# Value matmuls of two key chunks in one run, in every second slot of an attention phase

## The chip, the cores and the metric

The kernel runs on one core of a Trainium2 chip. The metric is the device time of one launch in microseconds (us). The engines are TensorE (PE in the profile, its weight loads PEld), VectorE (DVE), ScalarE (ACT), GpSimd (POOL) and SyncE (SP, which issues most DMAs). TensorE writes its products into PSUM, from where ScalarE and VectorE read them.

## The reference: what is computed

The input `x` is 16 batches of 512 tokens of 128 numbers. Four stages follow one another, each `x + f(layernorm(x))`: attention "a", a mixture of experts, attention "b", the same mixture of experts.

```python
scores = einsum('bhqd,bhkd->bhqk', q * scale, k)      # 16 heads of 8 numbers
scores = scores + position_bias * 8.0                 # in attention a only
attn = softmax(scores, axis=-1)
ctx_out = einsum('bhqk,bhkd->bhqd', attn, v)          # the value products
y = ctx_out.transpose(0, 2, 1, 3).reshape(B, S, N_EMBD) @ Wo + bo
```

The mixture of experts takes the best two of eight experts for each token. The change touches the value products of both attentions and nothing else.

## The kernel before

Both attentions are built by one function, `attention_phase`; their tiles are called `aa_...` and `ab_...`. It works batch by batch, and a batch has 16 slots, one for each head. In slot h of the step of batch s TensorE does for four chunks `c` of 128 tokens:

- line 510, called a below: the scores of 128 queries against 512 keys for batch s+1, which only serve to find each row's maximum. VectorE takes the maxima of two chunks at a time (line 750). The PSUM tile `a_ps` has room for two such pairs, and line 509 lets TensorE begin a pair when the pair before the last has been read.
- line 518, called b: the transposed scores of batch s, with the maximum already subtracted by extra rows. ScalarE takes their exponential into `probs` (line 589). `b_ps` has two halves, and line 517 lets TensorE write a half when its last exponential has been taken.

So the stream is a, b, a, b (called a pair below, as it feeds one reduction of VectorE), twice in a slot. The value products (line 494) multiply a chunk of the exponentials with the values. The four heads of a group of four slots stand side by side in the columns of the array (`o_ps[32 * j: ...]`, 9 columns each), so four of these matmuls belong together. A matmul of float32 is carried out in two passes, which is why the trace shows eight for four. A group's products are made during the next group: its four chunks one in each slot, the first at the end of its slot (c = 3), the others in the middle (c = 1). When the fourth is done ScalarE copies `o_ps` out (line 573), four slots after the group's own last exponential.

At the end of most slots stands one use of the single PSUM tile `spare` (`SPARE_USES`, with its uses by slot): transposes of the normalised input (xT), of the heads and of the output (outT), the projections q, k, v and y, and the transposes of the maxima. Each begins when the one before it has been read (`spare_free`). ScalarE and VectorE have their readings and other small work at fixed places between exponentials and reductions (`SCALAR_SIDE`, `VECTOR_SIDE`: slot, tile or pair, what). In attention a GpSimd multiplies each head's exponentials by a table for the position bias (lines 625 and 627). Each engine executes its instructions in the order in which they are written; steps 1 to 12 are a hardware loop of two steps a turn.

Of the kernel before, what the change touches and what calls it, by code (L numbers as in the profile page):

```python
# [14 lines left out]
TILES = SEQ // P  # L15
HEADS, HEAD_DIM = 16, 8
GROUPS, GROUP = 4, 4
# [44 lines left out]
def wait(eng, sem, value):  # L62

    if isinstance(value, int) and value <= 0:
        return
    eng.wait_ge(sem, value)
# [177 lines left out]
def attention_phase(nc, sems, tag, x_sb, mv_all, rstd, ident, w_dram, rel_bias):  # L244
# [4 lines left out]
    with ExitStack() as ctx:  # L249
# [42 lines left out]
        with nc.Block() as block:  # L292
            @block.sync
            def _(sp):
                for i, n in enumerate(("wq", "wk", "wv", "wo")):
                    dst = w_sb[:, i, :]
                    if len(w_dram[n].shape) == 3:
                        dst = dst.rearrange("p (h d) -> p h d", d=HEAD_DIM)
                    sp.dma_start(dst, w_dram[n]).then_inc(weights_loaded, 16)
                for i, n in enumerate(("bq", "bk")):  # L300
                    sp.dma_start(qk_bias[:, i:i + 1], w_dram[n]).then_inc(weights_loaded, 16)
                bv_dst = bv_rows[:]
                if len(w_dram["bv"].shape) == 3:
                    bv_dst = bv_dst.rearrange("p (h d) -> p h d", d=HEAD_DIM)
                sp.dma_start(bv_dst, w_dram["bv"]).then_inc(weights_loaded, 16)
                sp.dma_start(bo_rows[:], w_dram["bo"]).then_inc(weights_loaded, 16)
                sp.wait_ge(weights_loaded, 16 * 8)
# [66 lines left out]
        with nc.Block() as block:  # L374
# [49 lines left out]
            @block.tensor  # L424
            def _(pe):
                def use_spare(st, what):

                    wait(pe, spare_free, st.at(lambda s: spare_index(what)(s) - 1))

                def transposes(out, src, rows):  # L430
                    for t in range(TILES):
                        last = nc.tensor.transpose(out[0:rows, t * P:(t + 1) * P], src(t), ident[:])
                    return last

                def spare_use(st, what, par):
                    if what in ("max_lo", "max_hi"):

                        if what == "max_lo":
                            pe.wait_ge(max_taken, st.at(lambda s: PAIRS * (s + 1) + PAIRS // 2))
                            src = row_max[:, 0:half * TILES]  # L440
                        else:
                            pe.wait_ge(max_taken, st.at(lambda s: PAIRS * (s + 1)))
                            src = row_max[:, half * TILES:HEADS * TILES]
                        use_spare(st, what)
                        last = nc.tensor.transpose(spare[0:half * TILES, 0:P], src, ident[:])
                    elif what == "xT":
                        pe.wait_ge(x_normed, st.at(lambda s: s + 3))
                        use_spare(st, what)
                        last = transposes(spare, lambda t: x_norm[:, t, :], P)
                    elif what in ("q", "k", "v"):  # L450

                        use_spare(st, what)
                        if what == "v":
                            for t in range(TILES):
                                last = nc.tensor.matmul(spare[:, t * P:(t + 1) * P], x_normT[:, t * P:(t + 1) * P],
                                                        w_sb[:, 2, :], start=True, stop=True)
                        else:
                            last = nc.tensor.matmul(spare[:], w_sb[:, "qk".index(what), :], x_normT[:],
                                                    start=True, stop=True)
                    elif what[:-1] == "heads":  # L460
                        g = int(what[-1])
                        batch_of = (lambda s: s - 1) if g >= 2 else (lambda s: s)
                        pe.wait_ge(heads_kept, st.at(lambda s: GROUPS * batch_of(s) + g + 1))
                        use_spare(st, what)
                        last = transposes(spare, lambda t: heads_raw[g % 2][:, t * P:(t + 1) * P], P)
                    elif what == "outT":

                        use_spare(st, what)
                        last = transposes(spare, lambda t: heads_out[:, t, :], P)
                    elif what == "y":  # L470

                        use_spare(st, what)
                        for t in range(TILES):
                            last = nc.tensor.matmul(spare[:, t * P:(t + 1) * P], heads_outT[:, t * P:(t + 1) * P],
                                                    w_sb[:, 3, :], start=True, stop=True)
                    last.then_inc(spare_full, 1)

                def value_products(st, par, on, slot):

                    g, c = slot // GROUP - 1, slot % GROUP  # L480
                    if not (on("B") if g >= 0 else on("tail")):
                        return
                    g, lag, which = (g, 0, par) if g >= 0 else (GROUPS - 1, 1, 1 - par)
                    if c == 0:
                        if biased:
                            pe.wait_ge(band_done, st.at(lambda s: HEADS * (s - lag) + GROUP * (g + 1)))
                        else:
                            pe.wait_ge(exp_done, st.at(lambda s: TILES * (HEADS * (s - lag) + GROUP * (g + 1))))
                        pe.wait_ge(v_ready, st.at(lambda s: s - lag + 1))

                        wait(pe, heads_kept, st.at(lambda s: GROUPS * (s - lag) + g))
                    for j in range(GROUP):
                        h = GROUP * g + j
                        last = nc.tensor.matmul(o_ps[32 * j:32 * j + V_COLS, :], v_aug[which][:, c, h, :],  # L494
                                                probs[:, h % (2 * GROUP), c, :],
                                                start=(c == 0), stop=(c == TILES - 1))
                    last.then_inc(pv_done, 1)

                def step(st, par, on):
                    for slot in range(SLOTS):  # L500
                        if on("A") and slot % half == 0:
                            pe.wait_ge(stack_loaded[slot // half], st.at(lambda s: 16 * per_half * (s + 2)))
                        if on("B") and slot % half == 0:
                            pe.wait_ge(max_stored[slot // half], st.at(lambda s: 16 * PARTS * (s + 1)))
                        for c in range(TILES):
                            if on("A"):
                                if c % 2 == 0:

                                    wait(pe, max_taken, st.at(lambda s: PAIRS * (s + 1) + 2 * slot + c // 2 - 1))
                                last = nc.tensor.matmul(a_ps[:, c, :],  # L510
                                                        q_stack[1 - par][0:A_ROWS, slot, c * P:(c + 1) * P],
                                                        k_stack[1 - par][0:A_ROWS, slot, :], start=True, stop=True)
                                if c % 2 == 1:
                                    last.then_inc(a_full, 1)
                            if on("B"):

                                wait(pe, exp_done, st.at(lambda s: HEADS * TILES * s + TILES * slot + c - 1))
                                nc.tensor.matmul(b_ps[:, c % 2, :],  # L518
                                                 k_stack[par][0:B_ROWS, slot, c * P:(c + 1) * P],
                                                 q_stack[par][0:B_ROWS, slot, :],  # L520
                                                 start=True, stop=True).then_inc(b_full, 1)

                            if c == (TILES - 1 if slot % GROUP == 0 else 1):
                                value_products(st, par, on, slot)
                        for at, what, stage in SPARE_USES:
                            if at == slot and on(stage):
                                spare_use(st, what, par)

                steps(pe, step)

            @block.scalar
# [1040 lines left out]
```

## Time and profile before

| | us |
|---|---|
| runs: median of 3 (lowest to highest) | 3073.25 (3068.41 to 3075.96) |
| profiled execution: span, first to last instruction | 3065.2 |
| busy in it: TensorE | 2544.0 (83%) |
| busy in it: VectorE | 1969.0 (64%) |
| busy in it: ScalarE | 1729.2 (56%) |
| busy in it: GpSimd | 1144.2 (37%) |

The profiled execution is known by its span alone; what lies around the span makes up some of the 8.05 us by which the median of the runs stands above it. The busy time of TensorE includes the time that a matmul needs to run through the array, in which the next is already running: how much room it has is read from the distance between starts. The granted clock is the share of full speed (2.4 GHz) at which the clock gate let TensorE run; 0.5 is its lower level (1.2 GHz).

### The profile page before, as it was taken

What the parts mean: (1) busy time and instruction counts of PE and PEld (TensorE: products, weight loads), DVE (VectorE), ACT (ScalarE), POOL (GpSimd) and SP (SyncE); (2) the same over time, 40 slices, a digit from 0 to 9 for tenths busy, and PEclk for the clock granted to TensorE, in tenths of its full rate; (3) what the DMA queues carried; (4) which work ended last, traced back from release to release, by engine and by line L of the source; (5) the groups of instructions that cost most, each with busy time, mean ns of one, the idle gap of its engine ahead of it and who ended that gap; (6) DMA issues with size and microseconds to landing.
All of it is one profiled execution on the core that took longest, in us unless ns stands there. A gap on an engine that the chain in (4) does not pass through costs nothing. (4 is left out here: it accounts for less than half of the span.)

```text
span 3065.2 us, 56977 instructions
## 1 busy us (share of the span) xinstructions
PE 2544.0 (83%) x15144; PEld 1266.7 (41%) x15145; DVE 1969.0 (64%) x3815; ACT 1729.2 (56%) x3979; POOL 1144.2 (37%) x1180
## 2 busy tenths in 40 slices
PE   1499999999999865899806999999999997499983
PEld 0123223323333254888701333333333324488872
DVE  3588788888798453233376887787788864432244
ACT  0167667667677623565502767777667774165651
POOL 2156556556555527470751100100001000665246
PEclk9899999999999967999956999999999997599996
DMA  7221111221121022231313121221221202133234
GB/s 188 74 58 61 51 58 47 63 58 47 54 57 53 2 74 81 88 110 57 100 35 83 56 63 51 61 60 48 65 58 49 63 17 62 56 103 96 76 85 116
DMA packets 251546, 205.59 MB, mean 67 GB/s; under 512 B 45200, under 2 KB 230640, under 8 KB 251376
## 3 DMA queue, kind: packets, MB, share of 16 engines
q1 hardware_dynamic: 235008, 170.35, 19.8%
q0 software_dynamic: 16384, 33.59, 3.5%
q14 instruction: 106, 0.87, 0.1%
q8 instruction: 48, 0.79, 0.1%
HBM read 128.23 MB, written 73.62 MB: 66 GB/s over the span
## 5 line engine op out<-in xcount | busy, mean ns | idle before, releaser
L750 DVE TENSOR_REDUCE ab_row_max<-ab_a_ps 128x2 f32<-128x1024 f32 x512 | 619.6, 1218 | 170.8 <-PE ab_a_ps L510 165.9
L589 ACT ACTIVATE aa_probs<-aa_b_ps 128x512 f32<-128x512 f32 x1024 | 558.2, 598 | 301.5 <-PE aa_b_ps L518 298.6
L750 DVE TENSOR_REDUCE aa_row_max<-aa_a_ps 128x2 f32<-128x1024 f32 x512 | 616.5, 1214 | 135.8 <-PE aa_a_ps L510 115.1
L589 ACT ACTIVATE ab_probs<-ab_b_ps 128x512 f32<-128x512 f32 x1024 | 557.9, 598 | 258.3 <-PE ab_b_ps L518 255.4
L625 POOL TENSOR_TENSOR aa_probs<-aa_probs,aa_band 128x576 f32<-128x576 f32 x256 | 360.3, 1407 | 404.8 <-ACT aa_probs L589 404.6
L1293 ACT ACTIVATE f_hiddenT<-f_up_ps,f_small_cols 128x128 f32<-128x128 f32 x1192 | 340.9, 368 | 226.5 <-PE f_down_ps L1248 214.1
L510 PE MATMUL aa_a_ps<-aa_k_stack,aa_q_stack 96*128 96x512 bf16 x1024 | 403.9, 401 | 54.0 <-DVE aa_row_max L750 39.0
L518 PE MATMUL ab_b_ps<-ab_q_stack,ab_k_stack 99*128 99x512 bf16 x1024 | 394.6, 388 | 32.9 <-ACT ab_probs L589 28.6
L510 PE MATMUL ab_a_ps<-ab_k_stack,ab_q_stack 96*128 96x512 bf16 x1024 | 399.6, 397 | 23.9 <-DMA ab_q_stack<-ab_parts_q 14.3
L518 PE MATMUL aa_b_ps<-aa_q_stack,aa_k_stack 99*128 99x512 bf16 x1024 | 396.7, 390 | 17.6 <-ACT aa_probs L589 13.4
L1239 PE MATMUL f_up_ps<-f_xsT,f_w_now 128*128 128x128 f32 x2384 | 339.2, 287 | 25.3 <-DVE f_w_now L1439 22.9
L1168 POOL DMA_INDIRECT f_row_space<-results_dram,f_slot_of x256 | 245.9, 961 | 301.3 <-DMA results_dram<-f_ys 224.8
L1239 PEld LDWEIGHTS f_up_ps<-f_xsT,f_w_now 128*128 128x128 f32 x2384 | 301.0, 198 | 43.9 <-issue 28.6
L1248 PE MATMUL f_down_ps<-f_w,f_hiddenT 128*128 x2384 | 315.2, 276 | 3.6 <-ACT f_hiddenT L1293 3.6
L1150 POOL DMA_INDIRECT sorted_dram<-f_row_space,f_slot_of x256 | 251.4, 982 | 147.5 <-issue 77.4
L1248 PEld LDWEIGHTS f_down_ps<-f_w,f_hiddenT 128*128 128x128 f32 x2384 | 290.2, 192 | 4.7 <-issue 4.7
L1445 DVE TENSOR_TENSOR f_ys<-f_down_ps,f_b_rows 128x128 f32<-128x128 f32 x298 | 86.3, 290 | 311.1 <-PE f_down_ps L1248 310.5
L494 PE MATMUL aa_o_ps<-aa_probs,aa_v_aug 128*9 128x512 f32 x2048 | 275.5, 612 | 6.4 <-POOL aa_probs L627 4.1
L494 PE MATMUL ab_o_ps<-ab_probs,ab_v_aug 128*9 128x512 f32 x2048 | 273.6, 608 | 1.5 <-ACT ab_heads_raw L573 1.5
L1439 DVE COPY f_w_now<-f_w 128x512 f32 x298 | 133.2, 449 | 196.2 <-issue 98.3
L604 POOL TENSOR_TENSOR ab_rest<-ab_proj,ab_q_parts 128x512 f32<-128x512 f32 x16 | 18.5, 1157 | 632.5 <-ACT ab_q_parts L538 632.5
L510 PEld LDWEIGHTS aa_a_ps<-aa_k_stack,aa_q_stack 96*128 96x128 bf16 x1024 | 100.1, 100 | 322.8 <-issue 143.1
(235 smaller groups left out, 2450.3 us busy)
## 6 DMA issues: line engine op xcount, KB each, us to landing
f_xs<-sorted_dram SPq DMA_DIRECT2D x298, 64.0 KB
results_dram<-f_ys SPq DMA_DIRECT2D x298, 64.0 KB
aa_k_stack<-aa_parts_k SPq DMA_DIRECT2D x96, 192.0 KB
aa_q_stack<-aa_parts_q SPq DMA_DIRECT2D x288, 64.0 KB
ab_k_stack<-ab_parts_k SPq DMA_DIRECT2D x96, 192.0 KB
ab_q_stack<-ab_parts_q SPq DMA_DIRECT2D x288, 64.0 KB
f_w<-in_L_ffn_w SPq DMA_DIRECT2D x32, 256.0 KB, 6.1
aa_parts_q<-aa_q_parts SPq DMA_DIRECT2D x16, 384.0 KB, 2.3
```

What stands on the lines that cost most here:

```text
L494: last = nc.tensor.matmul(o_ps[32 * j:32 * j + V_COLS, :], v_aug[which][:, c, h, :], probs[:, h % (2 * GROUP), c, :], start=(c == 0), stop ...
L510: last = nc.tensor.matmul(a_ps[:, c, :], q_stack[1 - par][0:A_ROWS, slot, c * P:(c + 1) * P], k_stack[1 - par][0:A_ROWS, slot, :], start=T ...
L518: nc.tensor.matmul(b_ps[:, c % 2, :], k_stack[par][0:B_ROWS, slot, c * P:(c + 1) * P], q_stack[par][0:B_ROWS, slot, :], start=True, stop=T ...
L589: nc.scalar.activation(probs[:, slot % (2 * GROUP), c, :], b_ps[:, c % 2, :], ACT.Exp).then_inc(exp_done, 1)
L625: nc.gpsimd.tensor_tensor(first, first, table, ALU.mult)
L750: nc.vector.reduce_max(row_max[:, TILES * slot + 2 * i:TILES * slot + 2 * i + 2], a_ps[:, 2 * i:2 * i + 2, :], AX.X).then_inc(max_taken, 1)
L1150: nc.gpsimd.indirect_dma_start(out=xs_dram[c % 2], in_=x_norm[:, CHUNK_START[c] + t, :], in_offset=None, out_offset=bass.IndirectOffsetOnA ...
L1168: nc.gpsimd.indirect_dma_start(out=result(c, i, t), out_offset=None, in_=ys_dram[c % 2], in_offset=bass.IndirectOffsetOnAxis(ap=slots(c, i ...
L1239: last = nc.tensor.matmul(up_ps[:, parity, span], w1_now[:, parity, span], xsT[:, parity, :], start=True, stop=True)
L1248: last = nc.tensor.matmul(down_ps[:, parity, 0:EMBD], hiddenT[:, parity, f * P:(f + 1) * P], w2_sb[:, bass.ds(e, 1), f, :].rearrange("p o ...
L1293: last = nc.scalar.activation(hiddenT[:, parity, span], up_ps[:, parity, span], ACT.Relu, bias=b1_cols[:, bass.ds(e, 1), f])
L1439: nc.vector.tensor_copy(w1_now[:, parity, :], w1_sb[:, bass.ds(e, 1), :].rearrange("p o n -> p (o n)")).then_inc(w1_ready, 1)
```

## The change

`value_products` is given the chunk. It is no longer called in every slot but in every odd one, after the first pair, and there for two chunks: 0 and 1 in the second slot of a group of four, 2 and 3 in the fourth.

```diff
-                def value_products(st, par, on, slot):
+                def value_products(st, par, on, slot, c):
 
-                    g, c = slot // GROUP - 1, slot % GROUP
+                    g = slot // GROUP - 1
...
-                            if c == (TILES - 1 if slot % GROUP == 0 else 1):
-                                value_products(st, par, on, slot)
+                            if slot % 2 == 1 and c == 1:
+                                for chunk in range(slot % GROUP - 1, slot % GROUP + 1):
+                                    value_products(st, par, on, slot, chunk)
```

The first place is on TensorE in attention b, from the end of slot 8's b to the use of `spare` for the maxima at the end of slot 9, a slot that keeps its value products (L494). Before:

```order
L510 MATMUL ab_a_ps<-ab_k_stack,ab_q_stack 128x512
L518 MATMUL ab_b_ps<-ab_q_stack,ab_k_stack 128x512
L494 MATMUL ab_o_ps<-ab_probs,ab_v_aug 9x512 x4
L510 MATMUL ab_a_ps<-ab_k_stack,ab_q_stack 128x512
L518 MATMUL ab_b_ps<-ab_q_stack,ab_k_stack 128x512
L510 MATMUL ab_a_ps<-ab_k_stack,ab_q_stack 128x512
L518 MATMUL ab_b_ps<-ab_q_stack,ab_k_stack 128x512
L445 MATMUL ab_spare<-ident,ab_row_max 32x128
```

The same rows of slot 9 on TensorE after the change:

```order
L510 MATMUL ab_a_ps<-ab_k_stack,ab_q_stack 128x512
L518 MATMUL ab_b_ps<-ab_q_stack,ab_k_stack 128x512
L494 MATMUL ab_o_ps<-ab_probs,ab_v_aug 9x512 x8
L510 MATMUL ab_a_ps<-ab_k_stack,ab_q_stack 128x512
L518 MATMUL ab_b_ps<-ab_q_stack,ab_k_stack 128x512
L510 MATMUL ab_a_ps<-ab_k_stack,ab_q_stack 128x512
L518 MATMUL ab_b_ps<-ab_q_stack,ab_k_stack 128x512
L445 MATMUL ab_spare<-ident,ab_row_max 32x128
```

The run has the chunk of slot 8 in it as well and stands where the run of four stood. The second place is TensorE's slot 10, between that use of `spare` for the maxima and the projection y (L474). Before:

```order
L445 MATMUL ab_spare<-ident,ab_row_max 32x128
L510 MATMUL ab_a_ps<-ab_k_stack,ab_q_stack 128x512
L518 MATMUL ab_b_ps<-ab_q_stack,ab_k_stack 128x512
L510 MATMUL ab_a_ps<-ab_k_stack,ab_q_stack 128x512
L518 MATMUL ab_b_ps<-ab_q_stack,ab_k_stack 128x512
L494 MATMUL ab_o_ps<-ab_probs,ab_v_aug 9x512 x4
L510 MATMUL ab_a_ps<-ab_k_stack,ab_q_stack 128x512
L518 MATMUL ab_b_ps<-ab_q_stack,ab_k_stack 128x512
L510 MATMUL ab_a_ps<-ab_k_stack,ab_q_stack 128x512
L518 MATMUL ab_b_ps<-ab_q_stack,ab_k_stack 128x512
L474 MATMUL ab_spare<-ab_w,ab_heads_outT 128x128 x4
```

Slot 10 on TensorE after the change:

```order
L445 MATMUL ab_spare<-ident,ab_row_max 32x128
L510 MATMUL ab_a_ps<-ab_k_stack,ab_q_stack 128x512
L518 MATMUL ab_b_ps<-ab_q_stack,ab_k_stack 128x512
L510 MATMUL ab_a_ps<-ab_k_stack,ab_q_stack 128x512
L518 MATMUL ab_b_ps<-ab_q_stack,ab_k_stack 128x512
L510 MATMUL ab_a_ps<-ab_k_stack,ab_q_stack 128x512
L518 MATMUL ab_b_ps<-ab_q_stack,ab_k_stack 128x512
L510 MATMUL ab_a_ps<-ab_k_stack,ab_q_stack 128x512
L518 MATMUL ab_b_ps<-ab_q_stack,ab_k_stack 128x512
L474 MATMUL ab_spare<-ab_w,ab_heads_outT 128x128 x4
```

The two pairs of an even slot now follow each other with nothing between them. The order on the other engines is unchanged.

## Rows read from the trace of the kernel before

**Rows 1.** Both attentions: us, busy time (x instructions) of each engine, granted clock, DMA.

```profile
160.00:1080.00 920.00, 864.56 (x4690) 280.66 (x4694) 744.68 (x1021) 637.84 (x1200) 529.33 (x568) 0.97 0.18 50
...
1674.00:2562.00 888.00, 854.53 (x4683) 278.00 (x4681) 682.96 (x1021) 637.08 (x1198) 64.98 (x56) 0.98 0.18 51
```

**Rows 2.** Timeline, slot 2: start, duration, engine, line, op [idle before <-releaser].

```profile
1900.63 0.60 PE L432 MATMUL ab_spare<-ident,ab_x_norm 128*128 128x128 f32 x4
1901.07 0.38 PE L510 MATMUL ab_a_ps<-ab_k_stack,ab_q_stack 96*128 96x512 bf16 x1
...
1901.72 0.38 PE L518 MATMUL ab_b_ps<-ab_q_stack,ab_k_stack 99*128 99x512 bf16 x1
1902.03 1.05 PE L494 MATMUL ab_o_ps<-ab_probs,ab_v_aug 128*9 128x512 f32 x8
1903.01 0.39 PE L510 MATMUL ab_a_ps<-ab_k_stack,ab_q_stack 96*128 96x512 bf16 x1
```

**Rows 3.** Timeline, PE, the last step of attention b, with value products alone.

```profile
2563.28 3.62 PE L494 MATMUL ab_o_ps<-ab_probs,ab_v_aug 128*9 128x512 f32 x32 [1.53 <-ACT ab_heads_raw L573]
2566.84 0.33 PE L432 MATMUL ab_spare<-ident,ab_heads_raw 128*128 128x128 f32 x1
```

**Rows 4.** Timeline, slots 11 and 12: three pairs between two runs.

```profile
2162.22 0.39 PE L510 MATMUL ab_a_ps<-ab_k_stack,ab_q_stack 96*128 96x512 bf16 x1
...
2162.45 0.38 PE L518 MATMUL ab_b_ps<-ab_q_stack,ab_k_stack 99*128 99x512 bf16 x1
...
2162.87 1.09 ACT L589 ACTIVATE ab_probs<-ab_b_ps 128x512 f32<-128x512 f32 x2 [0.87 <-PE ab_b_ps L518]
...
2163.09 1.23 DVE L750 TENSOR_REDUCE ab_row_max<-ab_a_ps 128x2 f32<-128x1024 f32 x1 [0.54 <-PE ab_a_ps L510]
...
2163.52 0.39 PE L518 MATMUL ab_b_ps<-ab_q_stack,ab_k_stack 99*128 99x512 bf16 x1
...
2164.37 0.39 PE L510 MATMUL ab_a_ps<-ab_k_stack,ab_q_stack 96*128 96x512 bf16 x1
...
2165.48 0.39 PE L518 MATMUL ab_b_ps<-ab_q_stack,ab_k_stack 99*128 99x512 bf16 x1
2165.80 1.05 PE L494 MATMUL ab_o_ps<-ab_probs,ab_v_aug 128*9 128x512 f32 x8
```

**Rows 5.** Timeline, slots 9 and 10, around the projection y.

```profile
2157.43 0.27 DVE L655 TENSOR_SCALAR ab_max_parts<-ab_spare 32x128 bf16<-32x128 f32 x1
...
2157.62 1.20 DVE L750 TENSOR_REDUCE ab_row_max<-ab_a_ps 128x2 f32<-128x1024 f32 x1
...
2158.76 0.27 DVE L659 SCALAR_TENSOR_TENSOR ab_max_rest<-ab_spare,ab_max_parts 32x128 f32<-32x128 f32 x1
...
2159.39 1.05 PE L474 MATMUL ab_spare<-ab_w,ab_heads_outT 128*128 128x128 f32 x8
2160.28 0.38 PE L510 MATMUL ab_a_ps<-ab_k_stack,ab_q_stack 96*128 96x512 bf16 x1
```

**Rows 6.** Groups by line, one batch of b: busy us, mean ns | idle before.

```profile
L718 DVE BATCH_NORM_STATS2 ab_stats<-x_sb 128x6 f32 x4 | 0.9, 278 | 0.0
...
L554 ACT ACTIVATE ab_proj<-ab_spare,ab_qk_bias 128x512 f32<-128x512 f32 x2 | 1.4, 692 | 0.0
...
L548 ACT COPY ab_x_normT<-ab_spare 128x512 f32<-128x512 f32 x1 | 0.6, 592 | 0.0
```

**Rows 7.** Timeline, attention a, slots 0 and 1: inside a loop turn, then across its end.

```profile
628.29 0.39 PE L510 MATMUL aa_a_ps<-aa_k_stack,aa_q_stack 96*128 96x512 bf16 x1 [1.21 <-DVE aa_row_max L750]
...
683.39 1.23 DVE L750 TENSOR_REDUCE aa_row_max<-aa_a_ps 128x2 f32<-128x1024 f32 x1 [3.71 <-issue]
...
684.67 0.61 PE L510 MATMUL aa_a_ps<-aa_k_stack,aa_q_stack 96*128 96x512 bf16 x1 [3.31 <-DVE aa_row_max L750]
...
686.49 1.90 PE L494 MATMUL aa_o_ps<-aa_probs,aa_v_aug 128*9 128x512 f32 x8
```

**Rows 8.** Windows: the stretch across that loop end.

```profile
682.00:690.30 8.30, 5.57 (x17) 1.50 (x18) 4.96 (x8) 1.79 (x3) 0.61 (x2) 0.59 0.35 84
```

## The prediction, written before the changed kernel ran

> **What bounds the kernel now.** The windows by stage come first: the two attentions take 920 and 888 us of 3065.2, and in them TensorE is busy for 94% and 96%, VectorE for 81% and 77%, ScalarE for 69% and 72% [rows 1]. The reader is to see that TensorE sets the pace, but that the two engines that empty PSUM have only a fifth to a third of their time left. Everything else in the kernel is untouched. Then the timeline of a slot: score matmuls start 0.22 us apart (1901.07 to 1901.72 is three steps), so a pair (a, b, a, b) is 0.875 us of TensorE. From the last b to the value products it is 0.31 us, and from there to the next a 0.98 us [rows 2]. A run of four thus costs 0.31 + 0.98 - 0.22 = 1.07 us.
>
> Last, a stretch with three pairs and no run between them [rows 4]. It gives the latencies of the buffers. A b starts at 2162.45 and its exponential at 2162.87: 0.42 later. Two exponentials take 1.09, so they start 0.49 apart and one lasts 0.60. The b that uses the same half again starts at 2163.52, which is 0.65 after that exponential's start. The reduction at 2163.09 frees its pair for the a at 2164.37, 1.28 after its start; it starts 0.42 after the pair's second a (0.86 after the first), and the next piece of VectorE's work can start 1.14 after it, from 2157.62 to 2158.76 [rows 5]. So PSUM is emptied more slowly than TensorE fills it: 0.49 for an exponential against a b every 0.44, 1.14 for a reduction against a pair every 0.875. Each pair after the first of an unbroken stretch waits. Two pairs end at 2.00 and not 1.75: the second pair's b stand at 0.64 + 0.65 = 1.29 and 1.13 + 0.65 = 1.79. Three end, with the copies and additions that stand there, at 2165.48 + 0.22 - 2162.22 = 3.48 and not 2.63. A run of value products is what lets ScalarE and VectorE catch up, since it needs neither.
>
> **What the change saves.** In the last step of attention b four chunks follow each other: 3.56 us from the first to the next instruction [rows 3], against 0.98 for one. A further chunk costs (3.56 - 0.98) / 3 = 0.86. A run of eight is then 0.31 + 0.98 + 0.86 - 0.22 = 1.93 instead of 2 x 1.07 = 2.14: 0.21 saved, 8 times a batch, 1.7 us a batch. Both halves of this have rows, so its bounds are close. The cost lies in the switch between matmuls over the whole array and matmuls in a quarter of its columns. The Trainium skill (TensorEngine Tiling (Array Packing), Key Properties) says that changing the tiling mode, other than changing the tile, drains TensorE; the trace agrees, with those 0.21 us; by that rule alone the kernel would be faster.
>
> **What the change costs.** The pairs now come in fours, split only by the uses of `spare` at the ends of the slots; those are the same before and after. I take a batch from run to run, with T = 0 at the first pair that is followed by another without a break, and count how long TensorE waits (before, after):
>
> - Slots 13 to 15 (0.26, 0.99). Pairs one and two end at 2.00. The third's a waits for the first reduction, 0.86 + 1.28 = 2.14, and its b for exponentials; it ends at 3.08 and not 2.63: 0.45. The transpose of the heads, 0.44 as the one of x [rows 2], brings 3.52. The fourth pair needs the second reduction, and that now stands behind the layernorm statistics, 0.8 [rows 6]: 0.86 + 1.14 + 0.8 = 2.79, plus 1.28 is 4.07. Wait 0.55.
> - Slots 9 to 11 (0.15, 0.90). The three pairs with the short transpose wait 0.35. Then y waits for `spare`, which VectorE frees with line 659, behind two reductions and line 655: reductions at 0.86 and 2.18, line 659 from 3.31 to 3.58, y at 3.63 and not 3.08. Before, the run of slot 10 hid this: line 659 was over at 2159.03 and y began at 2159.39 [rows 5].
> - Slots 3 to 5 (0.25, 0.62) and 5 to 7 (0, 0.62). The two adjacent pairs lose 0.25. The transpose of the heads then waits until ScalarE has read q or k out of `spare`: exponentials at 0.64 and 1.13, the copy from 1.63 to 2.32 [rows 6], so 2.37 and not 2.00.
> - Slots 1 to 3 (0.15, 0.75). ScalarE's copy of xT, 0.59 [rows 6], starts at 1.63, the next exponentials at 2.12 and 2.61; the last pair's b, due at 2.33, waits until 2.77, its second 0.06 more: 0.25 + 0.44 + 0.06.
> - Slots 7 to 9 (0.25, 0.48). The same with a shorter chain, as outT gives 0.44.
> - Slots 11 to 13 (0.86, 0.86): the stretch of rows 4 is the same, only what follows it moves.
> - Slots 15 to 1 (0.86, 1.00): a fourth pair waits 0.09 for slot 0's first reduction and 0.05 for its b.
>
> The sum is 2.78 before and 6.22 after: 3.44 us more waiting a batch, less 1.7 saved, is 1.7 us longer. The steps of a batch of which some stages are absent (the first and the last two) I count as two whole ones, so 15 batches and 25 us in each attention.
>
> In attention a GpSimd and VectorE hinder each other, and slots 0 and 1 are paced by VectorE already (1.21 us of waiting for it [rows 7]); there the saving and the loss both go into that wait, about 0. At the ends of the loop's turns, five in each attention, VectorE comes back late (3.71 of issue) and TensorE waits for it in slot 1 (3.31 left over) [rows 7]. Before, slot 0's run lay in that wait; now its chunk lies behind it: 0.86 us, and about 1.65 at the lower clock, where a run is 1.90 long and not 1.05 [rows 2, 7]; the granted clock is 0.59 over that stretch [rows 8]. That is 8 us in attention a. In attention b the stall stands ahead of slot 0's run in either order: 0.
>
> Removed waits: TensorE's for `heads_kept` and for GpSimd's last head come a slot later and can only shrink. ScalarE's copy of the heads still follows a run that ends before the next group. No DMA moves. Sum: 25 + 25 + 8 = 58 us on the profiled span of 3065.2, which is 3123; the median of the runs stands 8 above that span, so 3131. The uncertain term is the waiting. Its bounds: 0 more (ScalarE and VectorE keep up after all), which gives 1.7 x 30 = 51 us faster; and 3.44 plus what a clock that falls more often takes, below.
>
> The Trainium skill (TensorEngine Tiling, PSUM Bottleneck) says that tiling speeds up TensorE but not the emptying of PSUM, which may become the bound. The trace agrees for this kernel (0.49 against 0.44, 1.14 against 0.875); by that rule the saving buys nothing.
>
> **Rivals.**
>
> - The drain decides. The 0.21 us comes back 256 times, and the waits are taken up by the slack of ScalarE and VectorE (28% and 23% of attention b). For it: the averages of rows 1. Against: rows 4, where with the same averages TensorE waits 0.86 us in 3.48. It would need the added waits to stay under 1.7 us a batch; with none at all the time is 3073 - 51 = 3022.
> - The two cancel: half of the waits that I count are not there (some copies done earlier, or a reduction a little shorter): 3073 within 9 us. The condition is 1.7 us of waiting too much in my walk; against it, the walk's 3.48 for the three pairs is what rows 4 show.
> - The clock. The longer pauses at the ten loop ends make TensorE run at 1.2 GHz for longer than before. It already does so there (0.59 over 8.3 us [rows 8], thus 0.82 x 8.3 = 6.8 us at the lower level, 3.4 us lost). Half as much again each time is 1.7 x 10 = 17 us: 3148.
> - The change doesn't do what it says: the second chunk, which adds onto the same `o_ps` rows, is held until the first is written. Rows 3 show 0.86 a chunk for exactly that, so hardly: 3138.
>
> **How the numbers follow.** 68% for 3131, 12% for the clock, 2% for held chunks, 9% each for the cancelling and for the drain. The likeliest's own range is 3110 to 3150 (half a us a batch either way, and the loop ends). To leave out no more than the cancelling and the drain the range is 3090 to 3155, its upper end a little above the clock's case. Differences under 0.3% (9 us) can't be told from none. Faster by more: 9%. Same: the cancelling, 8%. Slower: 83%.
>
> **What would show it.** Right: runs of sixteen passes, 1.9 us long; the period of a full batch in attention b 1.7 us longer; the largest new waits of TensorE in slot 15 on line 750's result, ahead of y (line 474) and ahead of the transposes after q and k; more idle time of ScalarE and VectorE before lines 589 and 750, in pieces of about 1.5 us during the runs. Wrong: waits there that are unchanged, a run of eight that is not near 1.93 us, or a difference that lies at the loop ends alone.

## The result: 51 us slower, and the profile after

| | before | after |
|---|---|---|
| median, us (lowest to highest) | 3074.22 (3068.41 to 3075.96) | 3125.47 (3121.33 to 3127.39) |
| ratio | 1 | 1.0183, 95% interval 1.0164 to 1.0203 |
| span of the profiled execution, us | 3065.2 | 3119.6 |
| TensorE's first to last instruction in attention a, us | 1034.8 | 1057.5 |
| the same in attention b, us | 965.7 | 996.2 |
| a full batch of attention b, run to run, us | 54.47 | 56.23 |

The forecast was 3131, with 3090 to 3155 as its range. The span grew by 54.4 us: 22.7 in attention a, 30.6 in attention b, and about 1 in all the rest.

The timeline of TensorE in attention b shows the new run (start, duration, engine, line, operation, then any idle time and its releaser):

```profile
1949.74 1.91 PE L494 MATMUL ab_o_ps<-ab_probs,ab_v_aug 128*9 128x512 f32 x16
1951.58 0.39 PE L510 MATMUL ab_a_ps<-ab_k_stack,ab_q_stack 96*128 96x512 bf16 x1
```

Sixteen passes and not eight, 1.84 from the run's start to the next a; with the 0.31 ahead of it and the 0.22 of a plain step, as in [rows 2], that is a cost of 1.93 us. The saving is there to the hundredth. So is the run's smaller busy time: line 494 in attention b fell from 273.6 to 252.9 us. The windows of the two attentions, which answer to [rows 1] (us busy, and instructions, of TensorE, its weight loads, VectorE, ScalarE and GpSimd, then granted clock and DMA), show where the rest went:

```profile
160.00:1100.00 940.00, 867.55 (x4682) 289.65 (x4680) 733.12 (x1021) 632.54 (x1200) 527.25 (x566) 0.97 0.17 48
1697.00:2615.00 918.00, 864.53 (x4683) 289.51 (x4681) 677.16 (x1021) 632.54 (x1198) 64.86 (x56) 0.98 0.17 50
```

VectorE and ScalarE are busy for less of attention b than before, 74% and 69%, with the same work. They didn't become the bound by their sums. They wait longer, and are late afterwards. The page's costliest groups (busy us, mean ns | idle before, and what ended it) and the waits (us in total, times, longest) say the same from both sides:

```profile
L751 DVE TENSOR_REDUCE ab_row_max<-ab_a_ps 128x2 f32<-128x1024 f32 x512 | 617.1, 1215 | 209.1 <-PE ab_a_ps L510 201.3
L590 ACT ACTIVATE ab_probs<-ab_b_ps 128x512 f32<-128x512 f32 x1024 | 558.9, 601 | 292.4 <-PE ab_b_ps L518 289.0
...
L494 PE MATMUL ab_o_ps<-ab_probs,ab_v_aug 128*9 128x512 f32 x2048 | 252.9, 613 | 1.5 <-ACT ab_heads_raw L574 1.5
...
PEld ab_b_ps L518 <- ACT ab_probs L590: 226.2, 526, 4.0
PEld ab_a_ps L510 <- DVE ab_row_max L751: 145.2, 229, 2.0
```

Before, the reduction and the exponential (lines 750 and 589 there) had 170.8 and 258.3 us of idle time ahead of them, and TensorE's two waits were 173.5 and 56.0 us. Both sides wait more: the emptying engines during the long runs, TensorE in the long stretches between.

Two of those stretches (a stretch runs from the run of value products of one slot to that of another), in the timeline of all engines. Slots 13 to 15 first:

```profile
2153.90 0.86 DVE L719 BATCH_NORM_STATS2 ab_stats<-x_sb 128x6 f32 x4
...
2154.68 1.21 DVE L751 TENSOR_REDUCE ab_row_max<-ab_a_ps 128x2 f32<-128x1024 f32 x1
...
2154.98 0.60 PE L432 MATMUL ab_spare<-ident,ab_heads_raw 128*128 128x128 f32 x4
...
2155.94 0.39 PE L510 MATMUL ab_a_ps<-ab_k_stack,ab_q_stack 96*128 96x512 bf16 x1 [0.36 <-DVE ab_row_max L751]
...
2156.91 1.90 PE L494 MATMUL ab_o_ps<-ab_probs,ab_v_aug 128*9 128x512 f32 x16
...
2158.75 0.39 PE L510 MATMUL ab_a_ps<-ab_k_stack,ab_q_stack 96*128 96x512 bf16 x1
...
2159.39 1.08 ACT L590 ACTIVATE ab_probs<-ab_b_ps 128x512 f32<-128x512 f32 x2 [1.73 <-PE ab_b_ps L518]
...
2159.61 1.23 DVE L751 TENSOR_REDUCE ab_row_max<-ab_a_ps 128x2 f32<-128x1024 f32 x1 [0.90 <-PE ab_a_ps L510]
```

The layernorm statistics take VectorE from 2153.90; the reduction behind them starts at 2154.68, and the a that needs its half of PSUM comes at 2155.94, 1.26 after that start and 0.96 after the transposes, which by themselves take 0.44. Then TensorE runs value products for 1.84 us, and ScalarE idles for 1.73. Now slots 9 and 10, which answer to [rows 5]:

```profile
2139.92 1.20 DVE L751 TENSOR_REDUCE ab_row_max<-ab_a_ps 128x2 f32<-128x1024 f32 x1
...
2141.05 0.27 DVE L660 SCALAR_TENSOR_TENSOR ab_max_rest<-ab_spare,ab_max_parts 32x128 f32<-32x128 f32 x1
...
2141.37 1.16 PE L474 MATMUL ab_spare<-ab_w,ab_heads_outT 128*128 128x128 f32 x8 [0.40 <-DVE ab_max_rest L660]
...
2142.37 0.38 PE L510 MATMUL ab_a_ps<-ab_k_stack,ab_q_stack 96*128 96x512 bf16 x1
```

The projection y waits for line 660 (659 before), which stands behind a reduction and reads `spare`. Before, y came 0.36 after line 659 was over, as slot 10 had a run ahead of it [rows 5]; now it comes 0.05 after.

### The profile page after: what moved, and what is told of

It reads as the page before. It is cut to its first block and busy times, and to the rows that moved or that the text cites. A ratio compares the mean times of both kernels' runs of the same rounds, so it can differ in the third digit from the quotient of the medians.

```text
span 3119.6 us, 56977 instructions
## 1 busy us (share of the span) xinstructions
PE 2562.6 (82%) x15144; PEld 1291.9 (41%) x15145; DVE 1952.0 (63%) x3815; ACT 1720.0 (55%) x3979; POOL 1143.2 (37%) x1180
## 5 line engine op out<-in xcount | busy, mean ns | idle before, releaser
L494 PE MATMUL aa_o_ps<-aa_probs,aa_v_aug 128*9 128x512 f32 x2048 | 258.4, 625 | 2.8 <-POOL aa_probs L628 2.8
L494 PE MATMUL ab_o_ps<-ab_probs,ab_v_aug 128*9 128x512 f32 x2048 | 252.9, 613 | 1.5 <-ACT ab_heads_raw L574 1.5
```

## The experiments

**The theory** was that a run of value products is the time in which ScalarE and VectorE empty PSUM; merging runs keeps their total nearly the same but puts the rest where it is of no use, since both halves of PSUM are empty before a long run is over (ScalarE and VectorE idled for 1.73 and 0.90 us in the one above). **Its rivals:** the longer runs cost by themselves (the switch, held chunks, the clock), whatever the emptying takes; or one queue order that happens to be bad makes all of it.

### Emptying made short, in both kernels

Exponentials and maxima are taken over 256 of the 512 columns; the other half of `probs` stays at the ones that a fill writes ahead of each attention.

```diff
+                nc.vector.memset(probs[:].rearrange("p a c q -> p (a c q)"), 1.0)
...
-                                nc.scalar.activation(probs[:, slot % (2 * GROUP), c, :], b_ps[:, c % 2, :],
+                                nc.scalar.activation(probs[:, slot % (2 * GROUP), c, 0:SEQ // 2], b_ps[:, c % 2, 0:SEQ // 2],
...
-                                                     a_ps[:, 2 * i:2 * i + 2, :], AX.X).then_inc(max_taken, 1)
+                                                     a_ps[:, 2 * i:2 * i + 2, 0:SEQ // 2], AX.X).then_inc(max_taken, 1)
```

On the kernel before:

> The kernel before, with the exponentials and the maxima taken over half of the columns only (the other half of the exponentials stays at ones written once at the start; the output is not the reference's). Emptying PSUM is then faster than filling it: an exponential about 0.39 us instead of 0.60, a reduction about 0.69 instead of 1.22. Theory (the pairs wait for the buffers): nearly all of the 2.8 us of TensorE's waiting a batch goes, 30 batches, less some 18 us for the two fills: about 3005 us. Rival (the drain at the change of tiling mode, or the clock, sets the time; buffers do not): within 15 us of 3092, the time before plus the fills.

On the changed kernel:

> The changed kernel with the same half columns and the same fill. Theory: the run of eight keeps its saving of 0.21 us, 8 times a batch, and loses nothing in waits, so this is 40 to 50 us FASTER than the kernel before with half columns, though at full columns it is 51 us slower. Rival (a long run is itself costly, by the clock or by what it does to TensorE): this one is slower than the kernel before with half columns by 30 to 50 us, as at full columns.

Measured: 2993.16 us on the kernel before (ratio 0.9749, 0.9728 to 0.9769) and 2954.05 on the changed one (0.962, 0.9602 to 0.9638). The change is now 39 us faster, where at full columns it is 51 us slower. The timeline of TensorE in the changed one, the transposes behind the copy of k in slot 6 of attention b and the y of slot 10:

```profile
2056.91 0.38 PE L511 MATMUL ab_a_ps<-ab_k_stack,ab_q_stack 96*128 96x512 bf16 x1
2057.13 0.38 PE L519 MATMUL ab_b_ps<-ab_q_stack,ab_k_stack 99*128 99x512 bf16 x1
2057.69 0.66 PE L433 MATMUL ab_spare<-ident,ab_heads_raw 128*128 128x128 f32 x4 [0.18 <-ACT ab_proj L556]
...
2070.27 0.38 PE L519 MATMUL ab_b_ps<-ab_q_stack,ab_k_stack 99*128 99x512 bf16 x1
2070.52 1.16 PE L475 MATMUL ab_spare<-ab_w,ab_heads_outT 128*128 128x128 f32 x8
```

The pairs run on at 0.22 a step, y follows at once, and of all the waits in a batch only the transposes behind the copies of q and k keep 0.4 each; no other is over 0.33. The long runs in themselves do no harm, so the first rival falls.

The size needs care: the two attentions share the 39 us unevenly, 32 in a and 8 in b. In b a batch fell from 52.35 to 51.64 and not by the full 1.7: its waits, counted as in the table further down, are 0.9 in the first of these kernels and 1.9 in the second. In a a batch fell by 2.05, most of it by another wait. GpSimd multiplies as many columns as before, so with short exponentials the first chunk of a group, in slots 12 and 0, comes to wait for that group's last head (the kernel before with half columns; us in total, times, longest):

```profile
PE aa_o_ps L495 <- POOL aa_probs L628: 21.2, 36, 2.4
```

In the changed one these chunks come a slot later and 2.4 are left, in one wait; at full columns the wait is 4.1 before. So attention b, which has no such multiplication, gives the clean comparison: the change makes it 30.6 us slower at full columns and 8 faster at half.

The kernel before came out 12 below its forecast, though the two fills cost nearly twice the 18 allowed for: the steps with maxima alone got 11 us shorter in each attention, and the last ones, with exponentials alone, 7.5 and 9.2, which the forecast left out.

### Which of the two engines

The exponentials alone made short in the changed kernel, with the same fill of `probs`:

> The changed kernel with the exponentials over half the columns (the rest stays at ones written once at the start; the output is not the reference's), the maxima in full. Theory (both engines set the waits, stretch by stretch): gone are those of the stretches 3 to 5, 5 to 7 and 7 to 9, left is what VectorE makes: 0.3 (slots 1 to 3), 0.9 (9 to 11), 0.8 (11 to 13), 1.0 (13 to 15), 0.95 (15 to 1): 3.9 us a batch instead of 6.2, thus 2.3 x 30 = 69 us faster than the changed kernel, less some 10 us for the fills: 3066. Rival (ScalarE alone sets the waits): as with both shortened, 2954. Rival (VectorE alone): 3125 plus the fills.

Measured: 3087.21 us, ratio 1.0059 (1.0036 to 1.0081), against 3066 expected. A batch of b came to 54.78, thus 1.45 less and not 2.3. The waits of the stretches 9 to 11, 11 to 13, 13 to 15 and 15 to 1 stand at 1.03, 0.82, 1.00 and 0.97, as the theory had it, since VectorE holds them. What the theory missed in a batch stands in the timeline of slot 4:

```profile
2106.71 0.68 ACT L556 ACTIVATE ab_proj<-ab_spare,ab_qk_bias 128x512 f32<-128x512 f32 x1
2106.89 0.38 PE L519 MATMUL ab_b_ps<-ab_q_stack,ab_k_stack 99*128 99x512 bf16 x1
...
2107.45 0.66 PE L433 MATMUL ab_spare<-ident,ab_heads_raw 128*128 128x128 f32 x4 [0.18 <-ACT ab_proj L556]
```

With short exponentials the pairs are through earlier, but the copy of q out of `spare` still ends at 2107.39, so the transposes wait for it as they did. Two such stretches keep 0.4 each. The 21 us by which the total was missed are about the size of another error, though. The fills were put at some 10 us; each takes 13.71 us of VectorE ahead of its attention's scores:

```profile
88.83 13.71 DVE L327 MEMSET aa_probs<- 128x16384 f32 x1 [3.48 <-issue]
...
1611.67 13.71 DVE L327 MEMSET ab_probs<- 128x16384 f32 x1 [3.46 <-issue]
```

From the last y of attention a to the first matmul of b it is 533.3 us here and 517.0 without the fill; in attention a, from TensorE's first instruction to its first score, 79.2 and 61.0. So the fills are 34.6 of the 3087. Without them the attentions lost some 70 us, as forecast, but in part by luck: the full batches gave less than their 69, and the last step of each attention, with exponentials alone, got 8 and 13 us shorter, which the theory hadn't counted. What this run shows is the stretches, not the total.

The maxima alone made short:

> The changed kernel with the maxima over half the columns (the output is not the reference's), the exponentials in full. Theory: ScalarE's part is left: 0.75, 0.62, 0.62, 0.48 (slots 1 to 9), 0.35 (9 to 11), 0.86 (11 to 13), 0.45 (13 to 15), 1.0 (15 to 1): 5.1 us a batch instead of 6.2, thus 1.1 x 30 = 33 us faster than the changed kernel: 3092, in attention a more, where slots 0 and 1 wait for VectorE. Rival (VectorE alone sets the waits): as with both shortened, 2954. Rival (ScalarE alone): 3125.

Measured: 3039.46 us, ratio 0.9899 (0.9868 to 0.9929), against 3092 expected: a miss of 53. Attention b's batch did what was expected, 56.23 to 55.03, with the waits of the stretches 9 to 11 and 13 to 15 down from 1.03 and 1.00 to 0.36 and 0.47 and the others as they were. The miss lies outside those batches. The windows from the first matmul of attention a to its first b, of the changed kernel and then of this one:

```profile
55.00:159.50 104.50, 54.38 (x110) 15.57 (x110) 52.58 (x64) 15.19 (x23) 12.72 (x9) 0.89 0.30 72
```

```profile
55.00:146.70 91.70, 43.55 (x111) 13.62 (x111) 35.96 (x64) 15.15 (x23) 12.73 (x9) 1.00 0.29 72
```

That lead-in has the a scores alone, and there the reduction sets the pace: 12.8 us less in a, and 11.4 in b. And in attention a, slots 0 and 1 (from slot 0's first score matmul to the transposes of x) fell from 7.96 or 9.08 to 6.49; in all a lost 57 us and b 24. So VectorE is worth far more than its share of the waits in a full batch; this run tells little on the total, and much on attention a.

### Two stretches, by the queue order alone

The statistics y.2 and y.3 behind two later reductions, in the changed kernel:

```diff
-    (12, 0, "y.1", "tail"), (12, 1, "heads0.0", "B"), (13, 0, "heads0.1", "B"), (13, 1, "y.2", "tail"),
-    (14, 0, "y.3", "tail"), (14, 1, "heads1.0", "B"), (15, 0, "heads1.1", "B"), (15, 1, "y.4", "tail"),
+    (12, 0, "y.1", "tail"), (12, 1, "heads0.0", "B"), (13, 0, "heads0.1", "B"), (14, 1, "y.2", "tail"),
+    (14, 1, "heads1.0", "B"), (15, 0, "heads1.1", "B"), (15, 0, "y.3", "tail"), (15, 1, "y.4", "tail"),
```

> The changed kernel with the layernorm statistics (y.2) moved from slot 13 to slot 14, behind the second reduction, and y.3 behind it to slot 15; nothing else. Theory: the wait of slot 15's first pair for the second reduction of the stretch (0.55 us, the statistics being in front of that reduction) goes: 0.55 x 29 = 16 us faster than the changed kernel, 3109. Rival (TensorE waits there for ScalarE or for the transpose): 3125, no change.

Measured: 3108.13 us, ratio 1.0126 (1.0109 to 1.0143). The timeline of slots 13 to 15:

```profile
2138.88 3.49 DVE L751 TENSOR_REDUCE ab_row_max<-ab_a_ps 128x2 f32<-128x1024 f32 x3 [0.60 <-PE ab_a_ps L510]
2142.28 0.86 DVE L719 BATCH_NORM_STATS2 ab_stats<-x_sb 128x6 f32 x4
```

```profile
2141.11 0.60 PE L432 MATMUL ab_spare<-ident,ab_heads_raw 128*128 128x128 f32 x4
2141.54 0.38 PE L510 MATMUL ab_a_ps<-ab_k_stack,ab_q_stack 96*128 96x512 bf16 x1
...
2142.51 1.90 PE L494 MATMUL ab_o_ps<-ab_probs,ab_v_aug 128*9 128x512 f32 x16
```

Three reductions now follow each other, the a behind the transposes waits no more, and the statistics fall into the long run, where VectorE was idle. The wait of the stretch went from 1.00 to 0.46, the batch from 56.23 to 55.71.

The step max_lo.1 half a slot earlier, so that `spare` is free for y:

```diff
-    (10, 0, "max_lo.1", "A"), (10, 1, "max_lo.2", "A"), (11, 0, "max_lo.3", "A"), (11, 1, "y.0", "tail"),
+    (9, 1, "max_lo.1", "A"), (10, 1, "max_lo.2", "A"), (11, 0, "max_lo.3", "A"), (11, 1, "y.0", "tail"),
```

> The changed kernel with line 660's reading of the maxima (max_lo.1, which frees the spare tile) moved from slot 10 to slot 9, directly behind the first reading; nothing else. Theory: y no longer waits for the spare tile (3.08 instead of 3.63 after the start of the stretch): 0.55 x 29 = 16 us faster than the changed kernel, 3109. Rival (y waits for the pairs ahead of it alone): 3125, no change.

Measured: 3107.07 us, ratio 1.0121 (1.0105 to 1.0138). The timeline around y:

```profile
2126.66 0.28 DVE L660 SCALAR_TENSOR_TENSOR ab_max_rest<-ab_spare,ab_max_parts 32x128 f32<-32x128 f32 x1
...
2127.44 1.06 PE L474 MATMUL ab_spare<-ab_w,ab_heads_outT 128*128 128x128 f32 x8
```

Line 660 is over 0.50 before y starts. The wait of the stretch went from 1.03 to 0.36, the batch to 55.56. Both waits are what the prediction called them, and beside the change's own ratio, 1.0183, each move gives back 17 or 18 us; but neither order is all of it: against the kernel before on the same chip, 3068.98, either is still 38 or 39 us slower. The second rival falls as a full explanation. No run has both moves; if they add up, they give back some 35 of the 51 us, and the rest lies in the other stretches.

### The other side: what the runs are worth where they stand

One merge only, in the kernel before, at the place where the theory has the stretch unchanged (slot 12's chunk into slot 13's run):

```diff
- if c == (TILES - 1 if slot % GROUP == 0 else 1):
+ if slot != 12 and c == (TILES - 1 if slot % GROUP == 0 else 1):
+     if slot == 13:
+         value_products(st, par, on, 12)
```

> The kernel before, with one of the four merges of the change: the chunk of slot 12 goes into a run of eight with that of slot 13, in both attentions; all other runs of four stay. Theory: the stretch of slots 11 to 13 waits 0.86 us in either order, so this merge brings its 0.21 us and costs nothing: 0.21 x 30 = 6 us faster than before, in attention a up to 0.17 us a batch more, where slot 12's run waits for GpSimd now: 0.997 to 0.998 of before. Rival (any merge costs, by the run's own length): slower, by 51 / 8 = 6 us.

Measured: 3058.63 us against 3070.27, ratio 0.9964 (0.9951 to 0.9977): 11.6 us faster. The wait of the stretch 11 to 13 went from 0.91 to 0.86 in b and from 1.09 to 0.86 in a. With the 0.21 saved that is 0.26 and 0.44 a batch, and over 15 batches each 10.5 us. The saving of a merge is real where it takes no rest away.

ScalarE's copy of the heads behind the second exponential, in slots 0 and 12 of the kernel before:

```diff
+ KEEP_LATER = (0, 12)
- if slot % GROUP == 0:
+ if slot % GROUP == 0 and slot not in KEEP_LATER:
...
+ if c == 1 and slot in KEEP_LATER:
+     if g >= 0 and on("B"):
+         keep_heads(st, g, 0)
+     if g < 0 and on("tail"):
+         keep_heads(st, g + GROUPS, 1)
```

> The kernel before, with ScalarE's copy of the heads in slots 0 and 12 moved from ahead of the slot's exponentials to behind its second one. No value product moves. Theory: in the three-pair stretches ahead of the runs of slots 12 and 0 the exponentials come 0.49 us earlier and the pairs end at 3.02 instead of 3.48; the run then waits for the copy until 3.26: 0.31 us less for each of the two, in attention b 0.62 x 15 = 9 us; in attention a about 0, as the run there waits for GpSimd and slot 1 for VectorE. 0.997 of before. Rival (ScalarE is not what these stretches wait for): 1.000.

Measured: 3062.44 us, ratio 0.9977 (0.9966 to 0.9989). In b the stretches 11 to 13 and 15 to 1 lost 0.23 each (0.31 was expected), 0.46 x 15 = 7 of the 7.8 us; attention a did not change.

The first chunk of each group after two pairs as all others, in attention b of the kernel before, so that no stretch has three pairs:

```diff
- if c == (TILES - 1 if slot % GROUP == 0 else 1):
+ if c == (TILES - 1 if biased and slot % GROUP == 0 else 1):
```

> The opposite of the change, in attention b alone: the first chunk of each group is multiplied after the first pair of its slot (c = 1) as the others are, so that the sixteen runs of four are spread evenly; attention a as before. Theory: the stretches lose their second adjacent pair: 0.25 us less in slots 4 and 8, 0.42 less in slots 12 and 0 (where the run waits 0.19 for the copy of the heads): 1.34 us a batch, 20 us in all, 3074 - 20 = 3054, 0.9935. Rival (the number of switches between full and quarter-array matmuls decides, which does not change): 1.000.

Measured: 3047.06 us, ratio 0.9925 (0.991 to 0.9941). TensorE's timeline from slot 11's run to slot 13's:

```profile
2102.03 1.04 PE L494 MATMUL ab_o_ps<-ab_probs,ab_v_aug 128*9 128x512 f32 x8
2103.00 0.39 PE L510 MATMUL ab_a_ps<-ab_k_stack,ab_q_stack 96*128 96x512 bf16 x1
...
2103.89 0.60 PE L432 MATMUL ab_spare<-ident,ab_heads_raw 128*128 128x128 f32 x4
...
2105.29 1.04 PE L494 MATMUL ab_o_ps<-ab_probs,ab_v_aug 128*9 128x512 f32 x8
2106.27 0.39 PE L510 MATMUL ab_a_ps<-ab_k_stack,ab_q_stack 96*128 96x512 bf16 x1
...
2108.37 1.05 PE L494 MATMUL ab_o_ps<-ab_probs,ab_v_aug 128*9 128x512 f32 x8
2109.35 0.39 PE L510 MATMUL ab_a_ps<-ab_k_stack,ab_q_stack 96*128 96x512 bf16 x1
```

Two pairs and the transposes in 2.29, then two pairs in 2.10, where [rows 4] have three at once in 3.58 (2162.22 to 2165.80) and leave one to the next stretch. The waits of a batch fell from 3.03 to 1.77. This is the change's opposite, the same number of runs spread more evenly, and it is faster by the same mechanism.

That in b, and the one merge in a:

> The run of e6 for attention b and that of e4 for attention a alone. Theory: the two add up: 20 + 3 to 6 us faster than before, 0.992. Rival: no gain in attention a, 0.9935.

Measured: 3045.4 us, ratio 0.9918 (0.99 to 0.9935). It is the fastest version here and beats both kernels, though it can't be told from the one before it.

## Why the prediction was right, and which step was not

- **The saving.** 0.21 a merge, 1.7 a batch: the run of eight costs the 1.93 forecast.
- **The waits.** TensorE's waits in a batch of attention b, in us, as the stretches' lengths less the work in them (before, after):

| slots | forecast | measured |
|---|---|---|
| 1 to 3 | 0.15, 0.75 | 0.16, 0.75 |
| 3 to 5 | 0.25, 0.62 | 0.31, 0.67 |
| 5 to 7 | 0, 0.62 | 0.01, 0.67 |
| 7 to 9 | 0.25, 0.48 | 0.32, 0.45 |
| 9 to 11 | 0.15, 0.90 | 0.17, 1.03 |
| 11 to 13 | 0.86, 0.86 | 0.91, 0.86 |
| 13 to 15 | 0.26, 0.99 | 0.27, 1.00 |
| 15 to 1 | 0.86, 1.00 | 0.87, 1.07 |
| sum | 2.78, 6.22 | 3.03, 6.50 |

3.47 more, less 1.72 saved, is 1.75; the batch grew by 1.76 (forecast 1.7). The walk with the latencies of [rows 4 to 6] held in every stretch within 0.13. The Trainium skill (TensorEngine Tiling (Array Packing), PSUM Bottleneck) says that tiling speeds up TensorE and not the emptying of PSUM, which may become the bound. The runs agree: with emptying at its full length the saving bought nothing, with half the columns it bought 8 us in attention b.
- **Attention b's total**: 25 forecast, 30.6 measured. The batches at the ends of the loop's turns cost 1.9 each, the others 1.76. The step that was too small is the edge: the first and the last two steps, counted as two whole batches (3.4 us), cost 0.8, 0.4 and 4.7. In the last the granted clock is 0.67 and 0.68 in two stretches of 10 us; the same step before had no such stretch below 0.83. In attention a the last step got 0.8 shorter, so nothing shows that the 4.7 belong to the change. Another 1.1 lie ahead of the first b, where no value product stands.
- **Attention a, the step that failed.** Outside slots 0 and 1 each full batch grew by 1.6, as forecast. Ordinary ends were put at "about 0" in slots 0 and 1, and the first three are (7.96 us before and after). The loop ends were put at 1.65 each, 8 us. The local mechanism is there at one of them, in the timeline that answers to [rows 7]:

```profile
695.09 1.22 DVE L751 TENSOR_REDUCE aa_row_max<-aa_a_ps 128x2 f32<-128x1024 f32 x1 [3.92 <-issue]
...
696.37 0.61 PE L510 MATMUL aa_a_ps<-aa_k_stack,aa_q_stack 96*128 96x512 bf16 x1 [4.79 <-DVE aa_row_max L751]
...
698.18 3.60 PE L494 MATMUL aa_o_ps<-aa_probs,aa_v_aug 128*9 128x512 f32 x16
...
701.72 0.61 PE L510 MATMUL aa_a_ps<-aa_k_stack,aa_q_stack 96*128 96x512 bf16 x1
```

TensorE waits 4.79 and not 3.31, and the run behind the wait is 3.60 and not 1.90; slots 0 and 1 are 1.42 longer here. But the five loop ends are 14.61, 12.72, 12.73, 12.80 and 14.88 us before and 13.48, 12.57, 13.95, 14.22 and 14.30 after: 0.8 more in all. Nor is that all, because the lower clock of the loop ends reached into slot 2 at three of them before and does not now. The windows behind the first loop end, of before and then of after, with the granted clock as third from the end:

```profile
337.10:343.00 5.90, 5.90 (x34) 2.12 (x32) 4.10 (x5) 4.24 (x8) 2.73 (x3) 0.86 0.00 0
```

```profile
338.90:344.80 5.90, 5.78 (x35) 1.81 (x34) 5.14 (x7) 4.44 (x9) 3.65 (x4) 1.00 0.00 0
```

Those three made 3.9 us before. So the loop ends gave about -3 and not +8. The forecast took one loop end, at one place of the clock's fall, for all five.
- **What came in its place.** At the four later ordinary ends in a (of seven) slots 0 and 1 are 9.08 and not 7.96, 4.5 us in all, as the clock goes to its lower level in slot 1. The window and TensorE's rows of one of them:

```profile
632.00:638.20 6.20, 5.21 (x24) 0.92 (x22) 6.02 (x8) 2.58 (x5) 2.54 (x4) 0.72 0.49 138
...
633.75 0.39 PE L510 MATMUL aa_a_ps<-aa_k_stack,aa_q_stack 96*128 96x512 bf16 x1 [0.99 <-DVE aa_row_max L751]
...
634.42 0.63 PE L518 MATMUL aa_b_ps<-aa_q_stack,aa_k_stack 99*128 99x512 bf16 x1
634.99 3.27 PE L494 MATMUL aa_o_ps<-aa_probs,aa_v_aug 128*9 128x512 f32 x16
```

The b takes 0.63 and the run 3.27, where at the higher level they take 0.38 and 1.90. The rival of the clock had the right thing at the wrong place: it priced it at the ten loop ends and at 17 us. So a's 22.7 is made of some 21 for the batches (25 forecast), -3 for the loop ends (8) and 4.5 for the clock (0), and its miss of 10 us hides that b came out 5.6 above its forecast. That 58 us were forecast for the span and 54.4 measured is in this part luck.
- **The other rivals.** "The drain decides" (3022) needed the waits to vanish in the slack that the averages show. The slack is there, and it is in the wrong places: 1.7 us at once during a run. "The two cancel" falls with the table, "held chunks" with the 1.93.

## What to carry to other kernels

An operation that leaves PSUM alone is rest for the engines that empty it, and rest can't be saved up beyond the buffers in PSUM: with two halves, a run longer than the emptying of both is lost time for them (here two exponentials take 1.09 us and the run 1.84). Before merging short runs to save switches, walk the stretch between two runs with three latencies from the trace (fill to read, read to read, read to reuse); where it is at its limit, spread the runs evenly instead, and merge only where the stretch between stays as it is. Put the emptying engine's own side work into the long runs: the two moves of a step in its order gave back 17 and 18 us. The Trainium skill (Perfetto Trace Analysis, Optimizing Scalar/DVE Operations) advises, for engines that aren't saturated but make others wait, to break instructions up; the case is this one, with VectorE and ScalarE at 74% and 69%, but only the order was changed here, and no run shows what smaller reductions would do.

## What the hardware showed that was not expected

In attention a the granted clock fell to the lower of its two levels, 1.2 GHz, in slot 1 of ordinary steps in the changed kernel, four times of seven, and in both kernels with one step of VectorE's order moved, four and three times, at partly other steps. It did so in no ordinary step of the kernel before, nor of the two with slot 13's run as the only merged one, nor in the changed one with short maxima, where slots 0 and 1 take 6.48 to 6.49 us in every ordinary step. With the exponentials alone short it fell again, three times, and slots 0 and 1 took 8.8 to 8.9 us there and 7.3 in the other ordinary steps. So the fall goes with a run of eight and with TensorE's wait for VectorE in slot 1 (0.99 us ahead of the fall shown; the kernel before has a run of four and waits 1.21), and is gone when either is. But the same run behind a like wait comes without a fall in the other steps, so what makes one step differ from the next stays open.

VectorE's reduction also sets the pace of the steps with a scores alone, and the granted clock is 0.89 in the window of attention a that ends with them; with half the columns it was 1.00, and the lead-in 12.8 us shorter.
